# Packing the last SwiGLU columns, reordering the first slot-attention step, and moving one ternary clip

## The edit

The last 64 gate columns and the last 64 up columns are stored side by side as one block of 128 (up first), so that the last unit of each half makes one product in place of two. The low part of that unit's hidden values goes into the free upper 64 partitions of the high part, and the down weights' last 64 rows are loaded twice, so that its down product has two passes in place of three. The first step of slot attention gets an order of its own on TensorE, ScalarE, VectorE and GpSimd; its Exp table is loaded at the start of the phase by a one-column activation, the pick of the slot weights moves ahead of the norm, and GpSimd's split of the value and gate weights moves ahead of its sine products. The clip of the second ternary weight moves from the last projecting step of the first attention to the cross attention, between the first two residuals; the norm's application there moves ahead of the first residual.

```diff
+LAST = HC[-1]
+COLS = {"gate": HID + LAST, "up": HID - LAST}
...
 for n in ("gate", "up"):
-    kept.update({f"{n}_hi": sb(f"{n}_hi", [128, KT, HID], F32R),
-                 f"{n}_lo": sb(f"{n}_lo", [128, KT, HID], F32R), f"{n}_f": sb(f"{n}_f", [128, KT, HID]), f"s_{n}": sb(f"s_{n}", [128, len(HC)])})
+    kept.update({f"{n}_hi": sb(f"{n}_hi", [128, KT, COLS[n]], F32R),
+                 f"{n}_lo": sb(f"{n}_lo", [128, KT, COLS[n]], F32R), f"{n}_f": sb(f"{n}_f", [128, KT, COLS[n]]), f"s_{n}": sb(f"s_{n}", [128, len(HC)])})
 kept.update(d_scale=sb("down_scale", [128, D]), d_w=sb("down_w", [128, len(HC), D]))
...
     norm.vector_low(dve, 0, 1)
-if isinstance(p, int) and p == PAIRS - 1:
-    ternary_clip(dve, c)
+if isinstance(p, int) and (p, c) == (PAIRS - 1, 0):
+    ternary_clip(dve, 0)
 if attn and not proj:
...
 norm.vector_stats(dve, 1, 1)
+norm.vector_apply(dve, 1, 1)
 residual(0)
-norm.vector_apply(dve, 1, 1)
+ternary_clip(dve, 1)
 residual(1)
...
+exp_table = sb("exp_table", [STACK, 1])
...
+if is_first(p, c):
+    pool.wait_ge(norm.xn_ready, 4 * B)
+    split_low(S_VG)
 if tail and (proj or attn):
...
 times_sine(0)
-if c == 0:
+if c == 0 and not is_first(p, c):
     split_low(S_VG)
...
+act.activation(exp_table[:, :], one_rows[0:STACK, :], ACT.Exp)
...
 if is_first(p, c):
+    swap_halves(0)
+    swap_halves(1)
     norm.scalar(act, 1, 1)
+    exp_slots()
+    swap_halves(2)
+    copy_es()
+    swap_halves(3)
+    copy_low_rank(1)
+    for b in range(HB):
+        copy_vg(b)
+    return
 if proj:
...
 if proj:
-    if c == 0 and not is_first(p, c):
+    if c == 0:
         split_high(S_VG)
     if c == 1 and more:
         split_high(S_QK0, 1)
-    if is_first(p, c):
-        copy_low_rank(1)
     swap_halves(2)
...
+                    def pick_weights(pair):
+
+                        dve.tensor_copy(ws2_pair[:, :], ws2[:, bass.ds(pair * 128, 128)]).then_inc(picked, 1)
+                    dve.wait_ge(ws2_done, 1)
+                    pick_weights(0)
...
-
-                    def pick_weights(pair):
-
-                        dve.tensor_copy(ws2_pair[:, :], ws2[:, bass.ds(pair * 128, 128)]).then_inc(picked, 1)
-                    dve.wait_ge(ws2_done, 1)
-                    pick_weights(0)
...
                             dve.tensor_tensor(xs, xs, sum_bank(proj, j)[:, :].rearrange("p (b n) -> p b n", b=2), ALU.add).then_inc(added, 1)
+                        if is_first(p, c):
+                            times_cosine(0)
+                            clip()
+                            times_cosine(1)
+                            norm.vector_low(dve, 1, 1)
+                            low_es()
+                            add_sine(0)
+                            times_cosine(2)
+                            add_sine(1)
+                            times_cosine(3)
+                            low_rank_low(1)
+                            add_sine(2)
+                            add_sine(3)
+                            silu(0)
+                            invert_sum(0)
+                            silu(1)
+                            causal_scores(0)
+                            invert_sum(1)
+                            silu(2)
+                            causal_scores(1)
+                            silu(3)
+                            return
                         if proj:
                             clip()
                         if attn:
                             shift_ok()
                         if tail and attn:
                             scale_and_gate(1)
-                        if is_first(p, c):
-                            norm.vector_low(dve, 1, 1)
                         if proj:
                             low_es()
                             times_cosine(0)
-                        if is_first(p, c):
-
-                            times_cosine(1)
-                            low_rank_low(1)
-                            times_cosine(2)
-                            times_cosine(3)
                         if proj:
                             invert_sum(0)
                             invert_sum(1)
-                        if proj and not is_first(p, c):
+                        if proj:
                             times_cosine(1)
...
     residual(1)
-if proj and not is_first(p, c):
+if proj:
     times_cosine(2)
...
     norm.tensor(pe, 3, 1)
+    slot_scores()
+    project_qk(2)
+    turn_slots()
+    project_qk(3)
+    slot_rank(1)
+    running_sum()
+    for b in range(3):
+        project_vg(b)
+    scores(0)
+    scores(1)
+    project_vg(3)
+    return
 if proj:
     slot_scores()
 if attn:
     into_slots()
-if proj and not is_first(p, c):
+if proj:
     project_qk(0)
-if proj:
     turn_slots()
-if proj and not is_first(p, c):
     project_qk(1)
 if tail:
     turn_out(0)
 if proj:
     project_qk(2)
-if is_first(p, c):
-    slot_rank(1)
 if tail:
...
 hidden_hi = sb("hidden_hi", [128, len(HC), HN], F32R)
-hidden_lo = sb("hidden_lo", [128, len(HC), HN], F32R)
+hidden_lo = sb("hidden_lo", [128, len(HC) - 1, HN], F32R)
 d_hi = sb("down_w_hi", [128, len(HC), D], F32R)
...
-    sp.dma_start(kept[f"s_{n}"][0:HC[-1], full:full + 1], a[f"s_{n}_last"]).then_inc(ffn1_down_in, 16)
+    rows = slice(0, LAST) if n == "up" else slice(LAST, 2 * LAST)
+    sp.dma_start(kept[f"s_{n}"][rows, full:full + 1], a[f"s_{n}_last"]).then_inc(ffn1_down_in, 16)
 sp.dma_start(d_int[:, 0:full, :], a["ffn1_down"][0:128 * full, :].rearrange("(m p) n -> p m n", p=128)).then_inc(ffn1_down_in, 16)
-sp.dma_start(d_int[0:HC[-1], full, :], a["ffn1_down"][128 * full:HID, :]).then_inc(ffn1_down_in, 16)
+for rows in halves:
+    sp.dma_start(d_int[rows, full, :], a["ffn1_down"][128 * full:HID, :]).then_inc(ffn1_down_in, 16)
...
-for cols in (slice(0, HID // 2), slice(HID // 2, HID)):
+for cols in (slice(0, COLS[n] // 2), slice(COLS[n] // 2, COLS[n])):
...
     if o == 4:
-        pool.wait_ge(ffn1_down_shift, 2)
+        pool.wait_ge(ffn1_down_shift, 1)
         for m in range(len(HC)):
-            r = HC[m]
-            pool.tensor_tensor(d_w[0:r, m, :], d_w[0:r, m, :], kept["d_scale"][0:r, :], ALU.mult).then_inc(ffn1_down_ready, 1)
+            pool.tensor_tensor(d_w[:, m, :], d_w[:, m, :], kept["d_scale"][:, :], ALU.mult).then_inc(ffn1_down_ready, 1)
     if o == 6:
         norm.pool(pool, 5, 0)
 for m in range(len(HC)):
-    r = HC[m]
     pool.wait_ge(ffn1_down_ready, m + 1)
-    pool.tensor_copy(d_hi[0:r, m, :], d_w[0:r, m, :]).then_inc(down_high, 1)
+    pool.tensor_copy(d_hi[:, m, :], d_w[:, m, :]).then_inc(down_high, 1)
 for m in range(len(HC)):
...
 if u == 4:
-    act.wait_ge(ffn1_down_in, 7 * 16)
-    for rows, ms in ((slice(0, 128), slice(0, full)), (slice(0, HC[-1]), slice(full, full + 1))):
-        act.activation(d_w[rows, ms, :], d_w[rows, ms, :].bitcast(I32), ACT.Copy, bias=-ZERO_POINT).then_inc(ffn1_down_shift, 1)
+    act.wait_ge(ffn1_down_in, 8 * 16)
+    act.activation(d_w[:, :, :], d_w[:, :, :].bitcast(I32), ACT.Copy, bias=-ZERO_POINT).then_inc(ffn1_down_shift, 1)
...
     act.wait_ge(gated, u - 1)
-act.activation(gate[u % 2][0:r, :], PROJ[u % 2][0][0:r, :], ACT.Silu,
-               scale=s_in["gate"][0:r, m:m + 1]).then_inc(silu_done, 1)
+rows = slice(0, r) if m < full else slice(LAST, 2 * LAST)
+act.activation(gate[u % 2][0:r, :], PROJ[u % 2][0][rows, :], ACT.Silu,
+               scale=s_in["gate"][rows, m:m + 1]).then_inc(silu_done, 1)
 if u:
...
     dve.wait_ge(hidden_high, u + 1)
-    dve.tensor_tensor(hidden_lo[0:r, m, :], hidden[u % 2][0:r, :], hidden_hi[0:r, m, :].bitcast(F32), ALU.subtract).then_inc(hidden_low, 1)
+    low = hidden_lo[:, m, :] if m < full else hidden_hi[LAST:2 * LAST, m, :]
+    dve.tensor_tensor(low, hidden[u % 2][0:r, :], hidden_hi[0:r, m, :].bitcast(F32), ALU.subtract).then_inc(hidden_low, 1)
 for u, (c, m) in enumerate(units):
...
     dve.wait_ge(hidden_low, u - 1)
-dve.scalar_tensor_tensor(out=hidden[u % 2][0:r, :], in0=PROJ[u % 2][1][0:r, :], scalar=s_in["up"][0:r, m:m + 1],
+dve.scalar_tensor_tensor(out=hidden[u % 2][0:r, :], in0=PROJ[u % 2][1 if m < full else 0][0:r, :], scalar=s_in["up"][0:r, m:m + 1],
                          in1=gate[u % 2][0:r, :], op0=ALU.mult, op1=ALU.mult).then_inc(gated, 1)
...
     c, m = units[u]
-    r, cols, n = HC[m], slice(c * HN, (c + 1) * HN), names[i]
+    cols, n = slice(c * HN, (c + 1) * HN), names[i]
     if m == 0:
         pe.wait_ge(norm.lo_ready, 2 * HB + 2 * c + 2)
-    split_product(pe, PROJ[u % 2][i][0:r, :],
-                  lambda kt: w_hi[n][:, kt, m * 128:m * 128 + r], lambda kt: w_lo[n][:, kt, m * 128:m * 128 + r],
-                  lambda kt: norm.hi[:, kt, cols], lambda kt: norm.lo[:, kt, cols]).then_inc(projected, 1)
+    split_product(pe, PROJ[u % 2][i][:, :],
+                  lambda kt: w_hi[n][:, kt, m * 128:(m + 1) * 128], lambda kt: w_lo[n][:, kt, m * 128:(m + 1) * 128],
```

(17 more changed lines are left out.)

## The program it belongs to

```python
x = x + _L0_attn_ref(_layernorm(x), ...)      # 16 heads, semantic + rotary scores, causal softmax
x = x + _L0_xattn_ref(_layernorm(x), ctx, ctx)  # sigmoid scores
x = x + _L0_ffn_ref(_layernorm(x), w1, w2)    # rows rounded to 8 bits, weights to -1, 0, 1
x = x + _L1_attn_ref(_layernorm(x), ...)      # slot attention, below
x = x + _L1_xattn_ref(_layernorm(x), ctx, ctx)  # causal softmax
x = x + _L1_ffn_ref(_layernorm(x), ...)       # SwiGLU, below
```

```python
# slot attention, 16 heads of 128, M = 64 slots, causal mask
q, k = rope(hs @ Wq.T), rope(hs @ Wk.T); v = hs @ Wv.T; g = hs @ Wg.T
s = clip(hs @ Ws1.T @ Ws2.T + bs2, -32, 32)
es, enz = exp(s), exp(-cumlogsumexp(s, over rows))
A = mask(q @ k.T * 128 ** -0.5)
qv = softmax(enz * (A @ es))
o = mask((qv * enz) @ es.T) @ v
out = (o * rsqrt(mean(o * o) + eps) * gain * silu(g)) @ Wo.T

# SwiGLU, 704 hidden columns, integer weights
W = (wq - 128.0) * scale[:, None]
out = (silu(x @ W_gate.T) * (x @ W_up.T)) @ W_down.T
```

## Baseline

| | |
|---|---|
| median of 3 runs | 891.21 us (890.3 to 892.88) |
| profiled execution, own time | 893.98 us |
| its span | 892.2 us |
| TensorE (PE) busy | 823.3 us, 92% |
| VectorE (DVE) busy | 696.6 us, 78% |
| ScalarE (ACT) busy | 587.5 us, 66% |
| GpSimd (POOL) busy | 503.8 us, 56% |
| mean granted TensorE clock | 0.979 |

### Profiler output for the unedited kernel

The page is one execution under the profiler, slowest core; times in us unless marked ns, Lnnn a source line. Parts: engine busy times, 40 slices in busy tenths (PEclk is TensorE's granted clock), DMA queues, the critical chain, the costliest instruction groups (busy, mean ns, idle before and its releaser), DMA issues. The chain is left out here.

```text
span 892.2 us, 17035 instructions
## 1 busy us (share of the span) xinstructions
PE 823.3 (92%) x5694; PEld 697.1 (78%) x5694; DVE 696.6 (78%) x1136; ACT 587.5 (66%) x1405; POOL 503.8 (56%) x441
## 2 busy tenths in 40 slices
PE   5899999999999887889999999999999997898898
PEld 3788888888888755677878888888888886776687
DVE  6867867867877787688988888888889885799533
ACT  5666666566587675467777777676777764776432
POOL 4677576576585100366777666676767665584000
PEclk9999999999999999899999999999999998899999
DMA  8210110110100000101010010101010000200001
GB/s 287 104 48 1 47 47 0 47 47 0 47 13 1 1 1 1 60 1 60 1 59 0 8 51 0 59 0 59 0 59 0 13 1 6 100 1 2 1 1 48
DMA packets 9272, 28.56 MB, mean 32 GB/s; under 512 B 1520, under 2 KB 6192, under 8 KB 7056
## 3 DMA queue, kind: packets, MB, share of 16 engines
q1 hardware_dynamic: 9232, 28.04, 9.1%
HBM read 26.98 MB, written 1.05 MB: 31 GB/s over the span
## 5 line engine op out<-in xcount | busy, mean ns | idle before, releaser
L156 PE MATMUL bank_pair<-xT_hi,a_w_hi 128*128 128x512 f32 x256 | 110.8, 433 | 1.5 <-DVE xT_lo L147 1.5
L156 PE MATMUL bank_pair<-xT_hi,a_w_lo 128*128 128x512 f32 x256 | 102.1, 399 | 0.0
L156 PE MATMUL bank_pair<-xT_lo,a_w_hi 128*128 128x512 f32 x256 | 102.1, 399 | 0.0
L156 PE MATMUL bank_pair<-a_w_hi,xT_hi 128*128 128x256 f32 (+1 forms) x256 | 92.7, 362 | 6.3 <-POOL a_w_lo L1229 3.7
L1248 POOL TENSOR_TENSOR a_swapped<-a_swapped,rope 128x512 f32<-128x512 f32 x64 | 88.4, 1400 | 10.3 <-ACT a_swapped L1322 10.3
L465 POOL TENSOR_TENSOR a_swapped<-a_swapped,rope 128x512 f32<-128x512 f32 x32 | 49.9, 1561 | 66.2 <-ACT a_swapped L573 66.2
L156 PE MATMUL bank_pair<-a_w_hi,xT_lo 128*128 128x256 f32 (+1 forms) x256 | 86.3, 337 | 0.0
L156 PE MATMUL bank_pair<-a_w_lo,xT_hi 128*128 128x256 f32 (+1 forms) x256 | 86.3, 337 | 0.0
L117 POOL TENSOR_TENSOR ln_rstd<-ln_var_eps,ln_power 128x4 f32<-128x4 f32 x12 | 12.6, 1052 | 88.4 <-DVE ln_var_eps L111 88.3
L542 ACT ACTIVATE og<-bank_pair,a_nmax 128x128 f32<-128x128 f32 x128 | 45.1, 378 | 23.2 <-DVE a_nmax L644 23.2
L156 PEld LDWEIGHTS bank_pair<-xT_hi,a_w_hi 128*128 128x128 f32 x256 | 49.2, 192 | 12.6 <-DVE a_qT L1443 4.4
(11 more groups left out here) (284 smaller groups left out, 2663.8 us busy)
## 6 DMA issues: line engine op xcount, KB each, us to landing
slot_w_raw<-in_w SPq DMA_DIRECT2D x8, 1280.0 KB, 5.4
a_w_raw<-in_w SPq DMA_DIRECT2D x7, 1024.0 KB, 4.8
x_ffn_w<-in_ffn_w SPq DMA_DIRECT2D x2, 1024.0 KB, 9.0
x<-in_x SPq DMA_DIRECT2D x2, 512.0 KB, 5.9
a_w_raw<-in_w SPq DMA_DIRECT2D x2, 512.0 KB, 8.0
ctx<-in_ctx SPq DMA_DIRECT2D x1, 1024.0 KB, 16.3
out<-x SPq DMA_DIRECT2D x4, 256.0 KB, 2.7
f_gate_f<-in_ffn_gate SPq DMA_DIRECT2D x1, 704.0 KB, 4.0
```

What stands on the lines that cost most here:

```text
L156: last = pe.matmul(out, w, x, start=(kts[0] == 0 and i == 0), stop=(kts[-1] == KT - 1 and i == len(passes) - 1))
```

## Measured

Run time went down by 0.75%.

The changed kernel took 885.59 us (median of 6, 882.43 to 887.55) against 891.14 us before (median of 6, 890.04 to 893.97): 5.55 us less. The ratio over all executions on record is 0.9925 with a 95% interval of 0.9904 to 0.9946, so a gain of 4.8 to 8.6 us; the ratio of the two medians alone, 0.9938, lies inside it. The profiled execution of the kernel before lies 2.8 us above its median, so the two spans (892.2 and 883.9 us) differ by more than the kernels do; the verdict rests on the medians, and the traces are read stage by stage.

What follows compares the result with a forecast made beforehand. It took SwiGLU to be bound by TensorE and slot attention's first step by waits; 2.9 + 5.5 + 0.3 = 8.7 us gave 882.5 us, with 80% on 879.0 to 886.0 us.

Steps and rivals of the forecast that it cites:

- SwiGLU was to give 2.9 us: SwiGLU's two last units: 1.86 us saved in the first half plus 1.0 us at the very end.
- whatever TensorE no longer does is time won: SwiGLU: TensorE works almost without a gap, so removed matmuls count as saved time, 2.9 us in sum.
- The halved projections: SwiGLU's last units: each loses half of a projection's 2.76 us for twelve matmuls, 1.38 us.
- The saving of a third of the down product: SwiGLU's last units: each loses a third of 1.43 us for twelve down matmuls, 0.48 us.
- the end would gain less than the first half: SwiGLU's very end: the chain through Silu, product and low part is no shorter, so 1.0 us counted, not 1.86.
- Slot attention's first step was to give 5.5 us: Slot attention's first step, bound by waits: some 6.3 us earlier by the new order, counted as 5.5 us.
- The mechanism: Slot attention's first step: reordering shortens TensorE's waits of 2.14 us for the exponential and 2.58 us for rotated keys.
- The lowered clock: Slot attention's first step: 16 small score matmuls behind the key wait take 3.28 us, read as a lowered clock.
- the danger: Before slot attention's second step: a new TensorE wait of nearly 2 us for VectorE may bring back a lower clock.
- the second step's first use of VectorE's mask 6.3 us earlier: Slot attention: VectorE reaches the second causal mask near 368 us; its first use, at 375.08 us, comes some 6.3 us earlier.
- The moved clip was to give 0.3 us: First attention: the clip held VectorE 2.19 us ahead of a row maximum, but TensorE had other work; 0.3 us.
- The feared slower case: Slot attention's first step: weight split and VectorE's order delay rotated keys, losing 6 us; 894 us; slower had chance 0.02.

## Afterwards

### Why the prediction was right in its direction and wrong in its parts

The main causes of the 5.55 us are two of about equal size. The new order of slot attention's first step, alone, took the kernel from 891.38 to 888.11 us. GpSimd's scaling of the last down-weight block on 128 partitions, a side effect of the packing, is the other: the changed treatment of the down weights alone took it from 891.23 to 888.17 us, and with only that scaling put back to 64 partitions the kernel was at 890.34 us beside 890.78 us before. With about 0.6 us of SwiGLU that makes some 7 us, inside the interval of 4.8 to 8.6 us for the whole change. The prediction had 882.5 us, a gain of 8.7 us; the time lay inside its range, but one large term of the sum was wrong, one too large, and one cause was missing. That it lay inside is in part luck: without the cause that nobody had foreseen, the new order and SwiGLU's 0.6 us would have given about 887.5 us (an estimate: 888.11 less 0.6), above the range's 886.0.

**SwiGLU was to give 2.9 us; it gave about 0.6.** The step that failed is that whatever TensorE no longer does is time won. The halved projections came as counted: 2.82 us in place of 4.19 for a unit. The saving of a third of the down product, counted from matmuls 0.12 us apart, turned into a loss: the two passes left alternate between 128 and 64 rows, and their matmuls start 0.31 us apart, so eight of them take 2.31 us where the twelve of 64 rows that they replace took 1.61. With all passes on 128 rows, in the otherwise unchanged new kernel, the spacing is 0.12 us again, the SwiGLU stage takes 49.8 us against 53.1 before, and the kernel 882.76 us. The 3.3 us of that stage show that the sum was sound but for this cost. They are a little more than the 2.9 us forecast because the kernel before paid for a row change too, at the ends of its runs of 64-row matmuls: its unit with such a run took 4.49 us where the others took 4.19, and the prediction counted it as 4.19. The forecast that the end would gain less than the first half (1.0 against 1.9 us) is borne out too: with equal rows the end gained 1.07 us, from 11.04 to 9.97.

**Slot attention's first step was to give 5.5 us; its stage gave 2.6 to 3.7.** The mechanism was right: the waits for the exponential and the rotated keys fell from 2.14 and 2.58 us to 0.30 us and nothing. The lowered clock that it read out of 3.28 us for sixteen score matmuls was there, too: the granted clock was 0.66 over the 5.0 us from 369.5 us, in which they ran, and the same matmuls took 1.95 us after. The prediction named the danger, a new wait of TensorE of nearly 2 us that might bring back a lower clock, but counted too little for it: it had the second step's first use of VectorE's mask 6.3 us earlier, and took 0.8 us off for the clock. That use came 5.4 us earlier (21.9 us after the first low-rank product in place of 27.3), and the clock took another 1.7 us before the second step's running sum, 2.6 and 2.9 us in the other two kernels with the same wait. The wait was 1.72 us, and in the 5.1 us behind it the granted clock was 0.67, where TensorE had been at 1.00 over the 19.3 us ahead of it. With seven useless matmuls in the wait the clock stayed at 1.00, the first step took 29.2 us against 30.8 with the change as it is, and 34.5 before: 5.3 us, about what was forecast, and the kernel took 883.42 us. The smaller part was VectorE: its second causal mask came 21.2 us after the first low-rank product, where the forecast had 20.2; two additions ran 1.79 and 1.17 us while GpSimd made its sine products, where such an addition took 0.63 to 0.69 us before.

**The moved clip was to give 0.3 us.** No run isolates it. From a row maximum of the first attention ahead of the clip's old place to the first product of slot attention, a stretch that holds both places, the three profiled kernels with the moved clip took 79.7, 79.7 and 80.3 us, and the five without it 80.2 to 80.6. The means differ by 0.5 us, but the ranges overlap, so a small gain of the clip is possible and not shown.

**What was missing** is the cross attention. One addition of VectorE took 3.07 us in the kernel before and 0.73 us after, because GpSimd's scaling ahead of two long products ended on 128 partitions in place of 64. From first to last row maximum that stage took 57.0 to 59.2 us in the three kernels with the 64-partition scaling and 54.9 to 55.3 us in the five without. By the change of the down weights alone it is worth 3.1 us, and by the single scaling, put back, 2.2 us. It filled most of the hole that the packing left, which is why the sum looked better than its parts.

The feared slower case, keys delayed by GpSimd's weight split ahead of the sine products, did not come: the score products, which read the rotated keys, started without a wait.

### What to carry to other kernels

Count a saved pass only after looking at the shapes of its neighbours: two passes with different row counts can cost more than three equal ones (2.31 us against 1.61 for the passes they replaced), and padding to equal rows gave the gain back. When a reordering shortens a stage, look at what the last wait in it does to the clock of the stage after, since filling 1.7 us of waiting with useless products shortened the stage by 1.6 us here, and the kernel's median by 2.2 us. And test a change in parts: the total of the packing alone (888.56 us) looked like its forecast, and came from another engine's side work.

### What was not expected of the hardware

A matmul of 256 columns that follows one with another row count started 0.31 us after it in place of 0.12, in both directions between 64 and 128 rows (the first change of such a run cost less, 0.21 us). Matmuls of 64 rows among themselves started 0.12 us apart. At a change of the row count the weight load of 0.19 us started with its own matmul; otherwise it started 0.12 us ahead of it. Why, no run here shows.

An addition of VectorE with both inputs in SBUF, started 0.45 us before GpSimd finished a run of multiplications, took 0.73 us when the last of them was on 128 partitions and 3.06 to 3.07 us when it was on 64; in the second case it ended 0.62 us after GpSimd's next two products. GpSimd's instruction took about as long in both forms (0.72 to 0.75 us). The Trainium skill, page "SBUF — State Buffer", section "Who interferes with whom", says that a VectorE instruction with two SBUF inputs contends with a GpSimd instruction that reads SBUF. That agrees with the 3.07 us; why the number of partitions decides who goes first, no run here shows.
